# Last layer: each slot of the attention loop laid out in 48 places, with value products one or two groups later

**Profile.** How to read it: one execution, slowest core, us unless ns; L and a number is a source line. 1 busy time by engine, 2 the same in 40 slices (tenths; PEclk the granted TensorE clock), 3 DMA queues, 4 the chain that set the end, 5 groups by cost and what they waited for, 6 DMA issues and landing times. The chain is left out here.

```text
span 2265.1 us, 32659 instructions
## 1 busy us (share of the span) xinstructions
PE 1884.8 (83%) x10276; PEld 999.3 (44%) x10276; DVE 1796.7 (79%) x2181; ACT 1381.4 (61%) x2604; POOL 1293.2 (57%) x954
## 2 busy tenths in 40 slices
PE   5798988889898987788985899955688988888886
PEld 5333333334343433344662688842244544445432
DVE  6699999899989999967879899868656665566673
ACT  2666767666767675465353787631476666766666
POOL 5689999999999999801333445446511111111265
PEclk6999999999999999899987899955899999999998
DMA  3355444445545555420030000022422332223112
GB/s 77 109 157 152 156 146 158 149 153 161 159 146 159 152 157 158 134 86 30 1 91 0 1 0 0 0 62 82 120 67 76 111 107 83 80 84 108 57 34 76
DMA packets 156309, 217.53 MB, mean 96 GB/s; under 512 B 31722, under 2 KB 68602, under 8 KB 155546
## 3 DMA queue, kind: packets, MB, share of 16 engines
q1 hardware_dynamic: 152074, 207.41, 30.3%
q0 software_dynamic: 4096, 8.40, 1.4%
HBM read 196.59 MB, written 23.86 MB: 97 GB/s over the span
## 5 line engine op out<-in xcount | busy, mean ns | idle before, releaser
L1035 POOL TENSOR_TENSOR m_dBx<-m_du,m_rowB 128x1024 f32<-128x1024 f32 x256 | 603.8, 2386 | 9.9 <-DMA m_rowB<-bc_rows 9.8
L758 PE MATMUL ps<-m_hC,ident 128*128 128x512 f32 x1024 | 517.2, 652 | 104.5 <-DVE m_hC L1117 104.2
L3195 DVE TENSOR_REDUCE a_mx<-ps 128x2 f32<-128x1024 f32 (+2 forms) x320 | 350.8, 1117 | 141.3 <-PE ps L2757 105.0
L2985 ACT ACTIVATE a_pT<-ps 128x512 f32<-128x512 f32 (+2 forms) x640 | 318.7, 558 | 225.6 <-PE ps L2780 199.4
L934 ACT ACTIVATE ps<-m_delta,m_A 128x512 f32<-128x512 f32 x512 | 332.8, 682 | 144.9 <-DVE m_hC L1117 113.1
L758 PEld LDWEIGHTS ps<-m_hC,ident 128*128 128x128 f32 x1024 | 205.4, 208 | 398.9 <-issue 238.3
L3356 POOL TENSOR_SCALAR_AFFINE_SELECT a_pT<-a_pT 128x512 f32<-128x512 f32 x104 | 66.1, 635 | 431.1 <-ACT a_pT L2985 430.8
L1117 DVE TENSOR_TENSOR m_hC<-ps,m_rowC 128x1024 f32<-128x1024 f32 x176 | 215.4, 1224 | 16.7 <-issue 1.3
L1108 DVE TENSOR_TENSOR_SCAN ps<-ps,m_dBx 128x1024 f32<-128x1024 f32 x88 | 201.1, 2285 | 30.0 <-POOL m_dBx L1035 16.6
L1045 POOL TENSOR_TENSOR m_hC<-m_h,m_rowC 128x1024 f32<-128x1024 f32 x80 | 194.6, 2432 | 45.2 <-DVE m_h L1108 45.0
L1108 DVE TENSOR_TENSOR_SCAN ps<-ps,m_carry,m_dBx 128x1024 f32<-128x1024 f32 x88 | 206.4, 2345 | 5.4 <-ACT m_dBx L959 4.5
(11 more groups left out here) (410 smaller groups left out, 3510.9 us busy)
## 6 DMA issues: line engine op xcount, KB each, us to landing
m_rowB<-bc_rows SPq DMA_DIRECT2D x256, 256.0 KB, 3.9
m_rowC<-bc_rows SPq DMA_DIRECT2D x256, 256.0 KB, 3.4
a_w<-in_L3f_w1T SPq DMA_DIRECT2D x39, 256.0 KB, 2.8
a_w<-in_L3f_w2T SPq DMA_DIRECT2D x39, 256.0 KB, 3.7
expert_rows<-in_zero_rows SPq DMA_DIRECT2D x39, 128.0 KB, 2.7
a_xs<-expert_rows SPq DMA_DIRECT2D x39, 128.0 KB, 2.9
expert_out<-a_y SPq DMA_DIRECT2D x39, 128.0 KB, 3.6
qk_parts<-a_part SPq DMA_DIRECT2D x18, 256.0 KB
```

The costliest lines, as they stand in the source:

```text
L758: mm = pe.matmul(ps[:, bankY + c, :], k.ident[:], hC[:, n % NBUF, c, :], start=False, stop=n % NS == NS - 1)
L1035: pool.tensor_tensor(dBx[:, n % NBUF], du[:, i % 2, :, chunk(i, x)], rowB[:, n % 4, :].unsqueeze(1).to_broadcast([P, HALF, CH]), ALU.mult) ...
L2985: act.activation(dst, src, ACT.Exp).then_inc(t_read, 1)
L3195: dve.tensor_reduce(mx[:, c % 2, :, es[0]:es[0] + len(es), t, x // CH], src, AX_X, ALU.max)\
```

**Starting point.**

| what | value |
|---|---|
| time, median of 3 (lowest to highest) | 2266.37 us (2261.76 to 2266.69) |
| span of the profiled execution | 2265.1 us |
| PE busy | 1884.8 us (83%) |
| DVE busy | 1796.7 us (79%) |
| ACT busy | 1381.4 us (61%) |
| POOL busy | 1293.2 us (57%) |

**Task.**

```python
def _L3_attn_ref(x, W_qkv, b_qkv, W_out, b_out):
    ...
    qkv = (x @ W_qkv + b_qkv).reshape(b, s, h, 3 * hd)      # 16 heads of 8
    ...
    logits = jnp.einsum('bshd,bkhd->bhsk', q, k) / np.sqrt(hd)
    ...
    logits = jnp.where(mask[None, None, :, :], -jnp.inf, logits)
    attn = jax.nn.softmax(logits, axis=-1)
    out = jnp.einsum('bhsk,bkhd->bshd', attn, v).reshape(b, s, d)
    return out @ W_out + b_out

def _L3_ffn_ref(x, router_w, w1, b1, w2, b2):
    ...
    top_k_probs, top_k_idx = jax.lax.top_k(router_probs, TOP_K)   # 2 of 8 experts
    ...
    for e in range(E):
        h = new_gelu(x_flat @ w1[e].T + b1[e])
        out_e = h @ w2[e].T + b2[e]
        output = output + cw[:, e:e + 1] * out_e
...
    x = x + _L3_attn_ref(xn, ...) + _L3_ffn_ref(xn, ...)
```

**Change tried.** A slot is laid out in 48 places, four to a group, and tables say at which place each piece stands. The order of pieces changes on TensorE, ScalarE, VectorE and GpSimd; no piece is added or taken away. The value products of a group come one or two groups after its exponentials instead of one; the transposed maxima come at place 2 instead of ahead of the slot, and their split comes in group 8 on GpSimd; the row transposes, both expert products, the projections, the turned sums and the output products have places of their own; the scatters of slot 2 all come in its first six groups. VectorE and the list of PSUM banks follow the same tables.

```diff
@@ -2316,17 +2316,27 @@
 FIRST_Q = [max(qc * CH, kt * P) for qc, kt in TILES]
 DIAG = [g for g, (qc, kt) in enumerate(TILES) if kt * P >= qc * CH]
 GROUPS = len(TILES)
-SHARE = (2, 2, 1, 1, 2, 2, 2, 2, 2, 2, 1, 1)
-BURST = 4
+PLACES = 4 * GROUPS
+SCORES_AT = (0, 4, 4, 11, 11, 16, 17, 20, 21, 22, 23, 26, 26, 30, 32, 33, 35, 38, 38, 45)
+ROWS_AT, DOWN_AT = (0, 3, 3, 18), (20, 24, 37, 37)
+UP_AT = (18, 18, 19, 19, 19, 19, 19, 19)
+PARTS_AT = (4, 13, 16, 19, 22, 40, 42)
+MAX_AT, SPLIT_AT = (2, 20), (8, 2)
+SUMS_AT = (7, 13, 16, 19, 22, 29, 30, 34, 40, 47, 47), \
+    (6, 12, 18, 20, 25, 26, 30, 36, 42, 46, 46)
+LAST_SUMS_AT = 0, 0
+COPY_AT = (20, 0), (18, 0)
+TURN_AT = (24, 18), (22, 35)
+MERGE_AT = (37, 31), (25, 36)
+OUT_AT = (42, 41), (32, 37)
 FIRST_SLOT, LAST_SLOT = 3, 13
 PROJECT = {1: 1, 5: 2, 9: 3}
-PARTS = 7
 PER_SLOT = {s: range((s - FIRST_SLOT) * NTILE // (LAST_SLOT + 1 - FIRST_SLOT),
                      (s + 1 - FIRST_SLOT) * NTILE // (LAST_SLOT + 1 - FIRST_SLOT))
             for s in range(FIRST_SLOT, LAST_SLOT + 1)}
 GATHER = {14: (0,), 15: (1,), 16: (2,), 17: (3,)}
 SPREAD = ((0, 0, 0, 1, 1, 1, 1, 1, 1, 1, 1, 1, 1, 1, 2, 2, 2, 2, 2, 2), (1, 1, 1, 1, 1, 1, 1, 1, 1, 1, 1, 1, 1, 1, 1, 1, 2, 2, 2, 2))
-SCATTER = (1, 1, 2, 2, 2, 2, 2, 2, 2, 1, 0, 0)
+SCATTER = (3, 3, 3, 3, 3, 2, 0, 0, 0, 0, 0, 0)
 ON_PE = (0, NI - 2, NI - 1)
 
...
+def pair_of(g, quarter):
+
+    return range(quarter, min(quarter + 2, len(TU[g])))
 
...
+def here(table, place):
+
+    return [i for i, p in enumerate(table) if p == place]
+
+
+def scored(s, place):
+    return here(SCORES_AT, place) if s < NI else ()
+
+
+def summed(s, place):
+
+
+    back = s >= NI
+    if 0 <= s - 3 < NI and place == LAST_SUMS_AT[back]:
+        yield s - 3, GROUPS - 1
+    if 0 <= s - 2 < NI:
+        for g in here(SUMS_AT[back], place):
+            yield s - 2, g
+
+
+def rows_of(s, place):
+    return [tiles_of(s)[j] for j in here(ROWS_AT, place) if j < len(tiles_of(s))]
+
+
+def ups_of(s, place):
+    return [(tiles_of(s)[i // 2], i % 2) for i in here(UP_AT, place) if i // 2 < len(tiles_of(s))]
+
+
+def downs_of(s, place):
+    return [tiles_of(s)[j] for j in here(DOWN_AT, place) if j < len(tiles_of(s))]
+
+
+def halves(s, place, table):
+
+
+    for half in here(table[s >= NI], place):
+        if 0 <= s - 2 - half < NI:
+            yield s - 2 - half, half
+
+
+def max_turned(s, place):
+    return 0 <= s - 1 < NI and place == MAX_AT[s >= NI]
+
+
+def projected(s, place):
+
+
+    if s in PROJECT:
+        for part in here(PARTS_AT, place):
+            yield PROJECT[s], part
 
 
 def merged_batch(s):
...
@@ -2376,24 +2436,15 @@
     return (s - 6) // 4 if s >= 6 and (s - 6) % 4 == 0 else None
 
 
-def turned_out(s, g):
+def by_batch(s, place, table):
 
 
     bb = merged_batch(s)
-    if (s, g) == (SLOTS - 1, 8):
+    if s == SLOTS - 1 and place == table[1][0]:
         yield B - 1, 0
-    if bb is not None and g in (4, 5) and (bb, g) != (B - 1, 4):
-        yield bb, g - 4
-
-
-def projected_out(s, g):
-
-
-    bb = merged_batch(s)
-    if (s, g) == (SLOTS - 1, 10):
-        yield B - 1, 0
-    if bb is not None and g in (8, 9) and (bb, g) != (B - 1, 8):
-        yield bb, g - 8
+    for u in here(table[s >= NI], place):
+        if bb is not None and (bb < B - 1 or u > 0):
+            yield bb, u
 
 
 def ring_tables():
...
@@ -2891,48 +2933,33 @@
                 pe.wait_ge(ready, 9)
                 pe.wait_ge(o_zero, 1)
                 for s in range(SLOTS + 1):
-                    f, b = s, s - 2
-                    front, back = f < NI, 0 <= b < NI
-                    if 0 <= s - 1 < NI:
-                        turn_max(s - 1)
-                    for g in range(GROUPS):
-                        units = range(sum(SHARE[:g]), sum(SHARE[:g + 1])) if front else ()
-                        if back:
-                            scoreT(b, g, 0)
-                        for i in units[:1]:
-                            score(f, i)
-                        if back and not front and len(TU[g]) > 2:
-                            scoreT(b, g, 2)
-                        if back and g > 0:
-                            sums(b, g - 1)
-                        if g == 0 and 0 <= b - 1:
-                            sums(b - 1, GROUPS - 1)
-                        if back and front and len(TU[g]) > 2:
-                            scoreT(b, g, 2)
-                        for j, kt in enumerate(tiles_of(s)):
-                            if g == j:
-                                turn_rows(kt)
-                        for i in units[1:]:
-                            score(f, i)
-                        if s == 0 and g == 0:
+                    b = s - 2
+                    for place in range(PLACES):
+                        g, quarter = divmod(place, 4)
+                        if 0 <= b < NI and quarter in (0, 2) and pair_of(g, quarter):
+                            scoreT(b, g, quarter)
+                        for i in scored(s, place):
+                            score(s, i)
+                        for kt, x in ups_of(s, place):
+                            up(kt, x)
+                        for c, x in summed(s, place):
+                            sums(c, x)
+                        for kt in rows_of(s, place):
+                            turn_rows(kt)
+                        for kt in downs_of(s, place):
+                            down(kt)
+                        if max_turned(s, place):
+                            turn_max(s - 1)
+                        for c, half in halves(s, place, TURN_AT):
+                            turn_sums(c, half)
+                        for x, u in by_batch(s, place, MERGE_AT):
+                            turn_out(x, u)
+                        for x, u in by_batch(s, place, OUT_AT):
+                            out_project(x, u)
+                        if s == 0 and place == 3:
                             count()
-                        for x, part in projected(s, g):
+                        for x, part in projected(s, place):
                             project(x, part)
-                        for j, kt in enumerate(tiles_of(s)):
-                            if g == 7 + j:
-                                down(kt)
-                        if g == BURST:
-                            for kt in tiles_of(s):
-                                for x in range(2):
-                                    up(kt, x)
-                        if g == 2 and 0 <= b - 1:
-                            turn_sums(b - 1, 1)
-                        if g == 6 and back:
-                            turn_sums(b, 0)
-                        for x, u in turned_out(s, g):
-                            turn_out(x, u)
-                        for x, u in projected_out(s, g):
-                            out_project(x, u)
 
             @block.scalar
             def _(act):
...
@@ -2972,9 +2999,10 @@
                         act.wait_ge(s_done, s_at["X", c - 1, half] + 1)
                     act.copy(oT[:, half, :], k.ps[:, bankO, :]).then_inc(sums_copied, 1)
 
-                def exps(c, g):
+                def exps(c, g, quarter):
                     w = WIDTH[g]
-                    for i, (r, es) in enumerate(TU[g]):
+                    for i in pair_of(g, quarter):
+                        r, es = TU[g][i]
                         n = t_at["E", c, g, i]
                         act.wait_ge(t_done, n + 1)
                         if i == 0 and c * GROUPS + g >= 3:
@@ -3038,20 +3066,18 @@
                     c = s - 2
                     if s == FIRST_SLOT:
                         when(act, VS, "teint")
-                    for g in range(GROUPS):
-                        if 0 <= c < NI:
-                            exps(c, g)
-                        for x, part in projected(s, g):
+                    for place in range(PLACES):
+                        g, quarter = divmod(place, 4)
+                        if 0 <= c < NI and quarter in (0, 2):
+                            exps(c, g, quarter)
+                        for kt, x in ups_of(s, place):
+                            if x == 0:
+                                act.wait_ge(s_t[kt % 4], 16 * 5 * (kt // 4 + 1))
+                            gelu(kt, x)
+                        for x, half in halves(s, place, COPY_AT):
+                            out(x, half)
+                        for x, part in projected(s, place):
                             project(x, part)
-                        if g == 0 and c > 0:
-                            out(c - 1, 1)
-                        if g == 4 and 0 <= c < NI:
-                            out(c, 0)
-                        if g == BURST:
-                            for kt in tiles_of(s):
-                                act.wait_ge(s_t[kt % 4], 16 * 5 * (kt // 4 + 1))
-                                for x in range(2):
-                                    gelu(kt, x)
 
             @block.vector
             def _(dve):
...
```

(121 more changed lines are left out.)

3 lines of the change are left out of this document (removed).

**Forecast.** The prediction took TensorE's program order in the expert slots as the bound. Gains of 12 + 11 + 11 + 2 = 36 us less 10 us for risks gave 26 us net: 2266 - 26 = 2240 us, range 2216 to 2268.

**Outcome.** The kernel now needs 2.6% less time.

The kernel takes 2205.05 us (median, 2201.91 to 2209.96) against 2266.53 us beside it: ratio 0.9743, 95% interval 0.9722 to 0.9764, 61 us by the medians. The profiled execution spans 2204.9 us against 2265.1 us.

What follows compares the result with a forecast made beforehand.

Steps and rivals of the forecast that it cites:

- the sum: Whole kernel: gains of 12 + 11 + 11 + 2 = 36 us, less 10 us for risks, net 26 us.
- the three larger waits: TensorE in expert slots: waits for exponentials 23.2 us, GpSimd's mask 13.7 us, turned maxima's reduction 12.1 us.
- score pairs and a late split: Score units paired at one place, new buffer waits, maxima split only in group 8: 10 us taken back together.
- The bound: Last layer's expert slots: TensorE's program order, not one engine's work, sets the time; TensorE about 88% busy.
- The ceiling: Eleven expert slots: TensorE idle some 5.5 us each, about 60 us, the most a new order can give.
- GpSimd's mask at the value products: Expert slots: value products a group or two behind their exponentials remove most of 13.7 us; 12 us counted.
- ScalarE's exponentials at the transposed scores: Expert slots: other products between the halves of a group may save half of 23.2 us; 11 us counted.
- the expert burst: Expert slots: the burst stays in one piece, still paced by its own activations; no gain counted.
- The maxima's term: Slot's edge: turning the maxima behind the next slot's first scores removes most of 12.1 us; 11 us counted.
- The first tiles: First row transpose waits 10.0 us for its tile's transfers; scatters ending four groups earlier save 2 us.
- The strongest rival: Score ring's two buffers become the pacer, half the gain missed: about 2280 us; chance of slower overall 0.14.

**Why the prediction was wrong in size.**

The kernel became 61 us faster, from 2266.5 to 2205.1 us; forecast were 26 us and a range down to 2216 us. The direction was right, the size was not. The step that failed is the sum. It had the size of the three larger waits that it priced about right; but it put nothing for two more waits and for busy time, which together gave 25 us in slots 4 to 13, and it took 10 us back for score pairs and a late split, where the waits at scores went down.

**The main cause.** The new order gives TensorE other work where it used to wait in the expert slots. In slots 4 to 13 its idle time fell from 56.9 to 11.0 us and the busy time of the same matmuls from 408.8 to 397.7 us: 57.0 of the 60.2 us between the profiled spans. Value products made one or two groups late, and scores and expert products placed to suit them, do this only together. With the value products alone put back to one group behind, the kernel took 2295 us, with the scores alone put back 2258 us, with the expert products alone put back 2277 us; with scores, expert products, turned maxima and the first copy of the sums all back and the value products still late, 2296 us, and with the value products back too, 2280 us. So in slots 4 to 13 late value products cost 24 us at the old places (476.4 to 500.1 us) and gave 66 us at the new ones (475.2 to 408.7). One spot shows how: right behind the GELUs a second expert product of 2.05 us now covers ScalarE's table load and exponentials, where the kernel before left TensorE idle for 1.01 and 0.54 us in most slots, and the old places with late value products for 1.99 us. That spot is about 15 of the 45.9 us of waits that went in slots 4 to 13; that the others went in the same way is argued from it, not shown place by place.

**The bound was named rightly.** The forecast took TensorE's order and not its work for what held the expert slots, and so it was: 88% busy before, 97% after (397.7 of 408.7 us).

**The ceiling was no ceiling.** The forecast took the idle time, some 60 us over eleven slots, for the most that an order can give. In ten slots alone 57.0 us went, 11.1 of them busy time. The same 576 matmuls of the second expert product show it: 76.8 us before, 72.3 after, with the granted clock no higher (0.99 and 0.98). One block of 16 takes 2.05 us, two blocks back to back 3.84 us, not 4.10: a join of two dense stretches saves some. The other half lies between groups: the busy times of all groups, summed, are 491.1 us before and 485.4 after, but groups overlap by 82.3 us before and 87.7 after. With the value products alone put back to one group behind, the sum was 485.3 us and the overlap 76.1, so waits that part the groups cost busy time on top of their own length. The Trainium skill, in Perfetto Trace Analysis under Tensor Engine Instruction, says that the profile estimates a matmul's end from the size of the instruction and does not observe it; no run here shows the true end. So how the 57.0 us divide into waits and busy time is modelled; that ten slots became 57.0 us shorter is not.

**The terms, one by one.** The waits of TensorE over all expert slots and the two behind them, before and after: for GpSimd's mask at the value products 13.7 and 1.9 us, where 12 us of gain were forecast; for ScalarE's exponentials at the transposed scores 23.2 and 11.4 us, where 11 were forecast. Two terms of slots 4 to 13 were left at nothing and were not: the first expert product's wait for the GELU (7.3 to 0.4 us), because the forecast called the expert burst one piece, while the change puts two products, a row transpose and a turned sum ahead of the other six; and the waits at the scores and the second products, most of them for score buffers (9.1 to 1.7 us). That second one was entered with the wrong sign: 10 us were charged for pairs of scores at one place, new waits for their buffers and the late split together. The score waits fell; of the three, only the late split cost what the trace shows, in slot 3. The third term left at nothing is the 11.1 us of busy time.

**The maxima's term was not worth its wait.** 11 us were forecast for turning the maxima inside the slot. The wait did go, 12.1 us to none, but with that piece alone put back the kernel took 2207.9 us, not told apart from 2205.1. In slots 4 to 13 9.5 us of wait came back at the edge, 3.7 us were taken off the transposed scores, and the ten slots were 4.9 us longer; slots 14 and 15 were 2.8 us longer, the stretch behind them 4.5 us shorter, for a reason that stays open. So this wait was in part another one moved.

**The first tiles went the other way.** 2 us of gain were forecast at the start of slot 3, and the slot grew by 6.1 us. The forecast counted on scatters that end four groups earlier. They end hardly earlier in time: GpSimd issued them 1.26 us apart on end in slot 2 of both kernels, the last at 1621.45 us before and 1619.18 after. The forecast named the late split as a risk; it bites in slot 2, where the split now stands behind all the scatters on GpSimd: TensorE waited 12.7 us for the maxima. With that split put ahead of the scatters the wait moved to the first tile (14.9 us) and the slot took 1.8 us less, so then the tiles' transfers after the last scatter hold it.

**The strongest rival did not come.** It had score buffers as the pacer, at 2280 us. Something of it is seen in another order: with only the scores in their old places, second products and row transposes waited 25.2 us for score buffers in ten slots, and the kernel took 2258 us. With the new places that wait is not there.

The sum failed as a form too: it priced each wait by itself. The three larger pieces, each put back alone, returned 90, 53 and 72 us, 215 us of a gain of 61 us.

Open: with value products, scores, expert products, maxima and the first copy all back the kernel took 2280 us, 15 us more than the kernel before. What it has more is mostly busy time of the same work at a lower granted clock: 12.8 us in slots 4 to 13 and 7.1 us in slots 14 and 15 (the part up to slot 2 was 8 us shorter). It keeps the turned sums, the split, the scatters, the projections and the output products at their new places, and which of them costs this was not separated. Nor is the 16 us that late value products cost there a fixed price: with the copy behind the GELUs they made the same order 10 us faster (2317 to 2307 us), as the copy's wait fell from 28.6 to 4.8 us.

**What to carry to other kernels.**

When one engine's program order is the bound, do not take its idle time for a hard ceiling: here ten slots with 56.9 us of it became 57.0 us shorter, since the profile's busy time fell too. Waits priced one at a time need not add up. Measure the order whole before judging its pieces: here scores, expert products or value products put back alone lost 53 to 90 us of a gain of 61. A consumer that is made late helps only if the gap that it leaves gets other work, so look first at the longest gap (here behind an activation burst and its table load) and ask what stands in it.

**What was not expected of the hardware.**

Behind some waits TensorE was slower, so that they cost more than their length. With value products, scores, expert products and maxima back and the copy of the sums still behind the GELUs, TensorE waited 2.86 us for that copy in a slot, and some 2 us later a pair of transposed scores of 512 columns took 0.61 us where it takes 0.39 at a granted clock of 1.00; over ten slots the clock was 0.92 (between the levels of 1.2 and 2.4 GHz, so part of the time at the lower) and the same work was busy for 437.9 us against 408.8 before the change. With the copy put ahead, the busy time was 421.6 us at 0.96. In the run with late value products at the old places, behind a wait of 1.99 us at the same spot, the value products behind it took 1.87 us instead of 1.05. Waits of 1.01 and 0.54 us there left the clock up in the kernel before (pairs of 0.39 us behind them, 0.99 over the ten slots), but not in the run with the same four pieces back and the copy ahead, where a turned sum follows them with 0.17 us more and the next pair takes 0.61 us. What decides between the two was not separated. The Trainium skill, in TensorE: Matmul & The Clock Gate under A second HAM failure mode: psum-queue depth-cycling, tells of a kernel that cycles through PSUM banks, where short and frequent idle times between groups of matmuls make the clock swing between its levels. The traces here agree in that waits of 1 to 3 us in a slot of some 48 us came with a mean clock of 0.92 to 0.96.

ScalarE's switch between the exponential and the GELU is a load of 1.28 us each way in every expert slot, in both kernels. It was not made shorter; the one behind the GELUs was covered.
